# Filling a two-layer transformer pipeline: the order of the first pairs, the first modulation's load and the layer-1 scalars rearranged

## The edit

Loads: the sync queue waits for the first modulation's weights before it issues the second to fourth quarter of X; the second modulation's weights and the integer down weights are issued after the first modulation's have landed. ScalarE runs one dummy Exp (into `TBL`) after the first two `front_hT`. Pair 2: GpSimd normalises it before the subtraction of pair 0, TensorE transposes it ahead of the second modulation and projects it ahead of the first head sums, and the six `keep_clock` matmuls are split into two ahead of the head sums and four behind the folds. VectorE: `front_max(f)` moves behind `mid_p2` and `mid_p1` in step 0 too; `gates` is split by layer, layer 0's before the loop's first products and layer 1's in step 0. The layer-1 diagonals `DG`, `MIX` and `BQU` move from VectorE to ScalarE. GpSimd's cast of `WGU0` moves into step 0.

```diff
             sp.dma_start(X[:, 0:4, :], xv[:, 0:4, :]).then_inc(S("x_in0"), 16)
             sp.dma_start(CF[:, :], const_f).then_inc(s_cf, 16)
             sp.dma_start(WQKV0[:, :], wqkv0).then_inc(s_w0, 16)
+            sp.wait_ge(S("wmod_in0"), 16)
             for g in range(1, 4):
                 sp.dma_start(X[:, 4 * g:4 * g + 4, :], xv[:, 4 * g:4 * g + 4, :]).then_inc(S(f"x_in{g}"), 16)
             sp.dma_start(WGU0i[:, :], wgu0).then_inc(s_wi, 16)
...
             act.dma_start(CM[:, 0:1], c0).then_inc(s_c, 16)
             act.dma_start(CM[:, 1:2], c1).then_inc(s_c, 16)
             act.dma_start(WM[:, 0, :], wmod0).then_inc(S("wmod_in0"), 16)
+            act.wait_ge(s_c, 32)
+            nc.scalar.activation(SC[:, :], CM[:, :], ACT.Silu).then_inc(S("silu_c"), 1)
+            act.wait_ge(S("wmod_in0"), 16)
             act.dma_start(WM[:, 1, :], wmod1).then_inc(S("wmod_in1"), 16)
             act.dma_start(WD0i[:, :], wd0).then_inc(S("wd0_in"), 16)
-            act.wait_ge(s_c, 32)
-            nc.scalar.activation(SC[:, :], CM[:, :], ACT.Silu).then_inc(S("silu_c"), 1)
             def modulation(l):
                 act.wait_ge(S("mod_ps"), l + 1)
                 nc.scalar.activation(MOD[:, l, :], B[(7, 4)[l]][:, 0:6], ACT.Copy).then_inc(S("mod_sb"), 1)
...
                     nc.scalar.activation(WQT[:, c, :], B[1 + h][:, 128 * n:128 * n + 128], ACT.Identity,
                                          bias=BQU[:, c:c + 1]).then_inc(S("prep_sb"), 1)
+            def layer1_diag():
+                act.wait_ge(S("gate_ok"), 2)
+                act.wait_ge(s_w1, 128)
+                nc.scalar.activation(DG[:, 0, :], ident, ACT.Identity, scale=GT[:, 1, 1:2]).then_inc(S("diag"), 1)
+                nc.scalar.activation(DG[:, 1, :], ident, ACT.Identity, scale=GS1[:, :]).then_inc(S("diag"), 1)
+                nc.scalar.activation(DG[:, 2, :], ident, ACT.Identity, scale=GBO[:, :]).then_inc(S("diag"), 1)
+            def layer1_mix():
+                act.wait_ge(S("gate_ok"), 3)
+                nc.scalar.activation(MIX[:, :], ident, ACT.Identity, bias=ROWM[:, :], scale=ONEC[:, 1, 0:1])\
+                    .then_inc(S("mix"), 1)
+                nc.scalar.activation(BQU[:, :], BQC[:, :], ACT.Copy, scale=UNIT).then_inc(S("mix"), 1)
             front_hT(0)
             front_hT(1)
+            act.wait_ge(S("constants_set"), 2)
+            nc.scalar.activation(TBL[:, 0:1], minus_half[:, 0:1], ACT.Exp)
             front_qkv(0)
             front_qkv(1)
             front_exp(0)
             modulation(1)
+            front_hT(2)
             front_exp(1)
-            front_hT(2)
             mid_tvT(0, 0)
             mid_tvT(0, 1)
             act.wait_ge(S("gate_ok"), 1)
...
                 if a is not None:
                     mid_tvT(a, 0)
                     mid_tvT(a, 1)
+                if i == 0:
+                    layer1_diag()
                 if m is not None:
                     back_z2(m)
                     back_h2T(m)
                 if n is not None:
                     front_hT(n)
+                if i == 1:
+                    layer1_mix()
             for g in range(4):
...
                 nc.scalar.activation(Z3T[:, 512 * g:512 * g + 512], B[6 + g % 2][:, :], ACT.Copy)\
                     .then_inc(S("z3T"), 1)
                 if g == 0:
-                    act.wait_ge(S("bias_ok"), 1)
+                    act.wait_ge(S("mix"), 2)
                     weight_q(0)
                     weight_q(1)
             act.wait_ge(S("a_ps"), 1)
...
             front_qkv(0)
             front_qkv(1)
+            front(2)
             modulation(1)
-            front(2)
-            keep_clock(6)
+            front_qkv(2)
+            keep_clock(2)
             mid_sum_heads(0, 0)
             mid_sum_heads(0, 1)
             mid_fold(0, 0)
             mid_fold(0, 1)
+            keep_clock(4)
             for i in STEPS:
                 n, f, a, m, b, _ = lead(i)
-                if f is not None:
+                if f is not None and i > 0:
                     front_qkv(f)
                 if b is not None:
                     back_gu(b, 0)
...
                 dve.wait_ge(S("mod_sb"), l + 1)
                 V.tensor_scalar(ONEC[:, l, :], MOD[:, l, 1:5:3], 1.0, None, ALU.add).then_inc(S("one_c"), 1)
-            def gates():
-                link(V.tensor_scalar(GS[:, :, :], MOD[:, :, 2:6:3], 0.0, 2.0, ALU.is_ge, ALU.mult))
-                link(V.tensor_scalar(GS[:, :, :], GS[:, :, :], -1.0, None, ALU.add))
-                link(V.tensor_scalar(GA[:, :, :], MOD[:, :, 2:6:3], -1.0, None, ALU.mult))
-                link(V.tensor_tensor(GA[:, :, :], GA[:, :, :], MOD[:, :, 2:6:3], ALU.max))
-                link(V.tensor_scalar(GA[:, :, :], GA[:, :, :], 0.25, None, ALU.max))
-                V.tensor_tensor(GT[:, :, :], GA[:, :, :], GS[:, :, :], ALU.mult).then_inc(S("gate_ok"), 1)
-            def layer1_mix():
+            def gates(l):
+                g = MOD[:, l, 2:6:3]
+                link(V.tensor_scalar(GS[:, l, :], g, 0.0, 2.0, ALU.is_ge, ALU.mult))
+                link(V.tensor_scalar(GS[:, l, :], GS[:, l, :], -1.0, None, ALU.add))
+                link(V.tensor_scalar(GA[:, l, :], g, -1.0, None, ALU.mult))
+                link(V.tensor_tensor(GA[:, l, :], GA[:, l, :], g, ALU.max))
+                link(V.tensor_scalar(GA[:, l, :], GA[:, l, :], 0.25, None, ALU.max))
+                if l == 0:
+                    V.tensor_tensor(GT[:, l, :], GA[:, l, :], GS[:, l, :], ALU.mult).then_inc(S("gate_ok"), 1)
+            def layer1_scalars():
+                link(V.tensor_tensor(GT[:, 1, :], GA[:, 1, :], GS[:, 1, :], ALU.mult))
+                link(V.tensor_scalar(GS1[:, :], GT[:, 1, 0:1], SCALE1, None, ALU.mult))
+                dve.wait_ge(s_w1, 128)
+                V.tensor_scalar(GBO[:, :], GT[:, 1, 0:1], BO[:, 0:1], None, ALU.mult).then_inc(S("gate_ok"), 1)
                 dve.wait_ge(S("one_c"), 2)
                 link(V.scalar_tensor_tensor(out=ROWM[:, :], in0=ONEC[:, 1, 0:1], scalar=-SHIFT, in1=MOD[:, 1, 0:1],
                                             op0=ALU.mult, op1=ALU.add))
-                link(V.tensor_scalar(ROWM[:, :], ROWM[:, :], UNIT, None, ALU.mult))
-                V.tensor_scalar(MIX[:, :], ident, ONEC[:, 1, 0:1], ROWM[:, :], ALU.mult, ALU.add).then_inc(S("mix"), 1)
-                dve.wait_ge(s_w1, 128)
-                V.tensor_scalar(BQU[:, :], BQC[:, :], UNIT, None, ALU.mult).then_inc(S("bias_ok"), 1)
-                dve.wait_ge(S("gate_ok"), 1)
-                V.tensor_scalar(DG[:, 0, :], ident, GT[:, 1, 1:2], None, ALU.mult).then_inc(S("diag"), 1)
-                V.tensor_scalar(DG[:, 1, :], ident, GT[:, 1, 0:1], SCALE1, ALU.mult, ALU.mult).then_inc(S("diag"), 1)
-                V.tensor_scalar(DG[:, 2, :], ident, GT[:, 1, 0:1], BO[:, 0:1], ALU.mult, ALU.mult)\
-                    .then_inc(S("diag"), 1)
+                V.tensor_scalar(ROWM[:, :], ROWM[:, :], UNIT, None, ALU.mult).then_inc(S("gate_ok"), 1)
             def weight_kv(n):
                 cols = slice(512 * (n % 2), 512 * (n % 2) + 512)
...
             first_stats(0)
             one_plus(0)
             first_stats(1)
+            gates(0)
             first_stats(2)
             front_max(0)
             first_stats(3)
...
             mid_p1(0, 0)
             mid_p1(0, 1)
             front_sum(1)
-            one_plus(1)
-            gates()
             for i in STEPS:
                 n, f, a, m, b, c = lead(i)
-                if i == 0:
-                    front_max(f)
                 if m is not None:
                     mid_p2(m, 0)
                     mid_p2(m, 1)
                 if a is not None:
                     mid_p1(a, 0)
                     mid_p1(a, 1)
+                if f is not None:
+                    front_max(f)
                 if i == 0:
-                    layer1_mix()
-                if f is not None and i > 0:
-                    front_max(f)
+                    one_plus(1)
+                    gates(1)
+                    layer1_scalars()
                 if c is not None:
                     back_x2(c)
                     stats(c, 2, "x2", c + 1, "mv3")
...
             front_z(0)
             front_z(1)
             first_rstd(1)
+            front_z(2)
             front_sub(0)
+            first_rstd(2)
             front_sub(1)
             mid_p1(0, 0)
             mid_p1(0, 1)
             front_norm(0)
-            front_z(2)
-            first_rstd(2)
             first_rstd(3)
-            pool.wait_ge(s_wi, 16)
-            G.tensor_copy(WGU0[:, :], WGU0i[:, :]).then_inc(S("w0_cast"), 1)
             for i in STEPS:
                 n, f, a, m, b, c = lead(i)
                 if a is not None:
...
                     front_z(n)
                 if f is not None:
                     front_sub(f)
+                if i == 0:
+                    pool.wait_ge(s_wi, 16)
```

(4 more changed lines are left out.)

## What the kernel has to compute

```python
x = L0_attn_input_seq_embs                                   # (1, 2048, 128)
mod = (_silu(L0_c) @ L0_wmod).reshape(1, 6, 1, -1)
sa, ca, ga, sb, cb, gb = ...                                 # the six parts of mod
ga = (2 * (ga >= 0) - 1) * jnp.maximum(jnp.abs(ga), 0.25)    # gb alike
h = _layernorm(x, axis=-1) * (1 + ca) + sa
x = x + ga * _L0_attn_ref(h, W_Q, W_K, W_V)
    # Q, K, V = h @ W.T in 16 heads of 8; softmax of K over its 8 dims gives, for each token,
    # tran_V = sum over heads of softmax(K)[d,h] * V[h,e]  (8 x 8); out = softmax(Q) @ tran_V
h = _layernorm(x, axis=-1) * (1 + cb) + sb
x = x + gb * _L0_ffn_ref(h, w_gate, w_up, w_down)            # silu(gate) * up, hidden 384, int weights
# layer 1: the same frame with its own modulation L1_c, L1_wmod, linear attention without a softmax
# (16 heads of 64), and 8 experts of which each token takes 2, plus a shared one
```

## Where the time went without the edit

| | before |
|---|---|
| time, median of 3 (lowest to highest) | 302.46 us (300.72 to 303.37) |
| the profiled execution: its time, its span | 304.81 us, 303.0 us |
| busy: PE, DVE, POOL, ACT | 240.9, 179.5, 184.7, 116.4 us |
| 21 to 27 us: PE busy, granted TensorE clock (share of full speed) | 2.85 us of 6, 0.50 |
| 27 to 33 us: PE busy, DVE busy, granted clock | 5.65 and 0.00 us of 6, 0.73 |
| 45 to 60 us: PE busy, DVE busy, granted clock | 14.42 and 14.60 us of 15, 1.00 |

### Its profile

The page is one execution under the profiler, slowest core; times in us unless marked ns, Lnnn a source line. Parts: engine busy times, 40 slices in busy tenths (PEclk is TensorE's granted clock), DMA queues, the critical chain, the costliest instruction groups (busy, mean ns, idle before and its releaser), DMA issues.

```text
span 303.0 us, 4645 instructions
## 1 busy us (share of the span) xinstructions
PE 240.9 (79%) x1335; PEld 178.0 (59%) x1335; DVE 179.5 (59%) x563; ACT 116.4 (38%) x253; POOL 184.7 (61%) x281
## 2 busy tenths in 40 slices
PE   8838579979979999898769857899979897967400
PEld 3427468768778887596769326457546465443200
DVE  2373569984986886512561698476646663634505
ACT  1241247665674843334062470533333332332000
POOL 2468553998897883550180173777777777777530
PEclk9875989998997999999965797999999997999855
DMA  6997000000000000000000070222122122122177
GB/s 197 371 381 327 3 0 1 3 0 0 2 1 0 3 0 0 2 0 0 2 2 2 0 141 16 50 58 53 51 47 56 52 55 53 53 47 59 44 209 206
DMA packets 17144, 19.33 MB, mean 64 GB/s; under 512 B 2560, under 2 KB 14464, under 8 KB 16864
## 3 DMA queue, kind: packets, MB, share of 16 engines
q1 hardware_dynamic: 13904, 12.89, 13.5%
q0 software_dynamic: 2496, 5.16, 6.9%
q10 hardware_dynamic: 720, 0.98, 0.9%
HBM read 14.36 MB, written 4.67 MB: 63 GB/s over the span
## 4 chain that ended last, share of the span: by engine, by line
PE 39%; DVE 8%; DMA 8%; POOL 6%; issue 5%; ACT 2%; SPq 2%; POOLq 0%; DVEq 0%
PE bank L930 6%; PE bank L948 5%; DMA WM<-z_rows,GI 4%; PE bank L864 3%; PE bank L645 3%; PE bank L632 3%; POOL WM L1571 2%; PE bank L847 2%; DMA y_rows<-W,DI 2%; PE bank L833 2%; DVE P L1308 2%; PE bank L604 2%; PE bank L855 2%; DMA W1s<-y_rows 2%; SPq L272 2%
## 5 line engine op out<-in xcount | busy, mean ns | idle before, releaser
L1571 POOL DMA_INDIRECT WM<-z_rows,GI x39 | 37.9, 971 | 16.0 <-issue 7.3
L1579 POOL DMA_INDIRECT y_rows<-W,DI x39 | 38.4, 986 | 13.3 <-issue 8.2
L930 PE MATMUL bank<-WGU,W 128*128 x78 | 40.8, 607 | 0.0
L1362 DVE TENSOR_SCALAR W<-bank,WROW 128x128 f32<-128x128 f32 x39 | 13.7, 351 | 32.3 <-PE bank L948 22.4
L527 ACT ACTIVATE W<-bank 128x256 f32<-128x256 f32 x39 | 15.0, 383 | 44.1 <-PE bank L930 44.1
L948 PE MATMUL bank<-WD1g,A 128*128 x156 | 26.8, 295 | 2.1 <-DVE A L1355 2.1
L948 PEld LDWEIGHTS bank<-WD1g,A 128*128 128x128 f32 x156 | 20.9, 195 | 10.5 <-issue 9.2
L632 PE MATMUL bank<-H2T,WGU 128*128 128x256 f32 x96 | 24.4, 380 | 0.0
L922 PEld LDWEIGHTS bank<-CF,WM 128*128 128x128 f32 x39 | 5.5, 142 | 31.1 <-DMA WM<-z_rows,GI 25.9
L520 ACT ACTIVATE W<-bank,MOD,ONEC 128x128 f32<-128x128 f32 x39 | 17.7, 454 | 9.9 <-PE bank L922 9.9
L1417 POOL TENSOR_TENSOR RS<-VE,minus_half 128x2 f32<-128x2 f32 (+1 forms) x24 | 19.8, 825 | 2.0
(11 more groups left out here) (209 smaller groups left out, 551.4 us busy)
## 6 DMA issues: line engine op xcount, KB each, us to landing
WGU<-wgu_dram SPq DMA_DIRECT2D x1, 2048.0 KB, 10.5
W1s<-y_rows SPq DMA_DIRECT2D x6, 256.0 KB, 5.2
z_rows<-Z SPq DMA_DIRECT2D x4, 260.0 KB, 4.9
X<-x_in_dram SPq DMA_DIRECT2D x4, 256.0 KB, 8.7
WD<-wd_dram SPq DMA_DIRECT2D x1, 1024.0 KB, 11.3
out_dram<-X SPq DMA_DIRECT2D x4, 256.0 KB, 2.6
WM<-wmod_dram ACTq DMA_DIRECT2D x2, 384.0 KB, 7.0
WM<-z_rows,GI POOLq DMA_INDIRECT x39, 2.6
```

The source lines that it names most:

```text
L930: mm(B[2 + j % 2][:, :], XT[j % 3], w[:, bass.ds(e * (2 * FE), 2 * FE)], start=True, stop=True)\
L1571: G.indirect_dma_start(GX[j % GATHERS], None, z_dram.ap(), bass.IndirectOffsetOnAxis(GI[:, j:j + 1].bitcast(U32), 0))\
L1579: G.indirect_dma_start(y_dram.ap(), bass.IndirectOffsetOnAxis(DI[:, j:j + 1].bitcast(U32), 0), YX[j % SCATTERS], None).then_inc(S(f"scatte ...
```

## Measured

The edit saved 3.2% of the run time.

| | before | after |
|---|---|---|
| median (lowest to highest) | 302.91 us (300.72 to 304.14) | 292.94 us (291.86 to 294.74) |
| profiled execution: time, span | 304.81, 303.0 us | 293.35, 291.5 us |
| 21 to 27 us: PE busy, granted clock | 2.85 us, 0.50 | 5.67 us, 0.71 |
| 27 to 33 us: PE busy, DVE busy, granted clock | 5.65, 0.00 us, 0.73 | 2.68, 5.83 us, 1.00 |

The ratio is 0.968, with a 95% interval of 0.961 to 0.976: 10 us less by the medians, 11.5 us between the two profiled executions (that of before lay 1.9 us above its median).

A forecast was written before the change was run, and what follows sets the result against it. The order of TensorE's and VectorE's programs binds the fill, no engine being full: second product 8.5 us earlier, residual about 7.5, half a us given back, so about 7 of 302.46 us: 295.5 us, between 292.5 and 298.7.

The forecast's parts named there:

- The waits in the fill: TensorE's wait for pair 2 and VectorE's 8.39 us wait for its projection go; second product near 25.9 us instead of 34.45.
- The price of the table load: In the fill, a dummy Exp takes the 1.28 us table load off the path to the first Exp.
- From the second product to the residual: VectorE needed 5.5 us there; added maxima and layer 1's gates, less the diagonals, make it about 1 us more.
- What is given back behind the residual: ScalarE's diagonals ahead of the second normalisation give back about half a us.
- The running pipeline keeps its rate: Behind the fill the pipeline keeps its rate, leaving about 7 us of 302.46 gained.
- The loads of the first modulation: Loading the first modulation's weights early is worth nothing, since its matmuls start right behind the transposes.
- The held-back X: Later X loads should land in time; the strongest opposite case has them stall VectorE's statistics and later weights: 304.5 us.

## Review

### Why the prediction held, and where its sum was off

Predicted were 295.5 us, 7 less, in a range of 292.5 to 298.7; measured 292.94, 10 less. The direction, the range and the mechanism of the fill were right, but the point's nearness hides two errors of opposite sign. The fill gave 4.8 us where the sum had 7; by it alone the kernel would take about 298.1 us (an estimate, 302.91 less 4.8), near the upper end of the range. The rest came from a faster clock later on, for which the sum had no term: that much of the hit is luck.

**Main cause of the 10 us.** About half is the fill: pair 2, the third pair of tiles, is normalised, transposed and projected ahead of the first head sums, in time in which GpSimd and TensorE stood idle. With that alone put into the kernel before, the second pair's residual came at 45.85 us, against 50.55 before and 45.76 with the whole change; with all but that, at 50.95. Other traces of the same two programs up to there had it at 50.02, and at 45.42 and 48.01, so the fill's 4.8 us are 2.0 to 5.1 from trace to trace. The other half, 6.2 us between the two traces and about 5 by the medians, is TensorE's granted clock behind the fill: 1.6 us at the sixth pair and 4.5 us in layer 1, where a stretch of unchanged code, from the attention's residuals to the first gather of rows for the experts, took 38.00 us before and 33.51 after.

**The waits in the fill: right.** The prediction took out TensorE's wait for pair 2 and the keep-clock matmuls, and VectorE's wait of 8.39 us for pair 2's projection, and put the second product at 25.9 us; it came at 25.41. Putting the product ahead of the maxima on VectorE was worth little alone: with the whole change but pair 2's move the product came 4.0 us earlier and the second residual 0.4 us later, in a fill with a lower clock (0.50 between 12 and 18 us, 0.72 before). The price of the table load, 1.28 us in the sum, is not shown. The load did leave the path to the first Exp, which started at 17.04 us instead of 18.95, and the first products ended at 21.6 instead of 23.1. But with pair 2's move alone, and the load still ahead of it, the first Exp started at 17.05 us; both runs had a clock of 0.97 between 12 and 18 us, and the kernel before 0.72. So what the dummy Exp is worth is not shown. The head sums came early without that clock as well: at 22.03 and 22.68 us in two more traces of the changed kernel's fill at 0.72 there. In the profiled execution TensorE's program, not the products, set the head sums: the projection of pair 2 took 2.93 us at half clock and the keep-clock matmuls ended at 22.0 us, just ahead of the sums at 22.15.

**From the second product to the residual: mis-sized.** The prediction gave it 5.5 us and about 1 more; it took 8.2 (25.41 to 33.64). The bank that the residual reads was full at 29.7 us (29.08 and 0.62); from there VectorE was at the maxima of pair 2, 0.65 us, and at small operations, 3.2 us, and TensorE stood idle for 4.36 us until the residual was out. The row of small operations for layer 1's gates and scalars stands ahead of the residual in VectorE's program, and three of them were slow. VectorE and GpSimd of the changed kernel in that place, from the timeline:

```profile
30.55 0.15 DVE L1040 TENSOR_SCALAR GS<-MOD 128x2 f32<-128x2 f32 x1
30.64 0.63 POOL L1499 TENSOR_TENSOR S<-QKV,MX 128x256 f32<-128x256 f32 x1
30.74 0.56 DVE L1041 TENSOR_SCALAR GS<-GS 128x2 f32<-128x2 f32 x1
31.23 0.62 POOL L1502 TENSOR_TENSOR S<-QKV,MX 128x256 f32<-128x256 f32 x1
31.33 0.55 DVE L1042 TENSOR_SCALAR GA<-MOD 128x2 f32<-128x2 f32 x1
31.80 0.82 POOL L1549 CAST WGU<-WGU0i 128x768 f32<-128x768 int32 x1
...
31.91 0.72 DVE L1043 TENSOR_TENSOR GA<-GA,MOD 128x2 f32<-128x2 f32 x1
32.67 0.17 DVE L1044 TENSOR_SCALAR GA<-GA 128x2 f32<-128x2 f32 x1
```

Each of the three began while GpSimd was at a wide operation and ended with it: 0.55 to 0.72 us, for two elements a partition, where their neighbours take 0.15 to 0.17. That is 1.3 us. Not every wide operation does this: in the kernel before, one such operation fell into GpSimd's normalisation of a tile (24.15 us) and took 0.16 us. The Trainium skill, GPSIMD Engine Reference, section Specifications, says that GpSimd shares its interfaces to SBUF with VectorE and that they contend when VectorE runs in a two-port mode or reads two SBUF inputs. The trace agrees as far as the times go: the last of the three reads two inputs, and whether the others ran in such a mode it does not show.

**What is given back behind the residual: mis-sized.** The prediction gave back half a us for the diagonals, now on ScalarE; 1.5 us went. From the residual to the second normalisation it took 3.06 us before (39.94 to 43.00) and 4.58 after (33.64 to 38.22). The three diagonals held it up by 0.88 us (the first began at 37.34). The other 0.64 us come from the second head sums, which took 3.07 us where they had taken 1.96: the clock during them was 0.60 (34.07 to 37.20 us) and had been 0.97 (40.30 to 42.40). The fill's gain was 4.8 us, not 7.

**The running pipeline keeps its rate: right for the pairs, wrong for the clock.** From the second residual to the fifth it is 35.49 us before and 35.45 after. What the sum left out is that a shift can change the clock that later stretches are granted. From the fifth to the sixth residual it took 13.89 us before, with a clock of 0.70 from 90 to 94 us, and 12.25 after, at 1.00. In layer 1 the clock fell behind the same idle time in both: before, it then stood at its lower level (0.50, 1.2 of 2.4 GHz) from 5 to 22 us behind the attention's residuals, though TensorE was full for most of that; after, it was back at 1.00 from 9 us behind them on, and it fell once more from 20 to 23 us. Three runs show that this does not hang on one part of the change. Pair 2's move alone had the stretch at 33.29 us. The change without that move, with nothing gained in the fill, had it at 33.20. And the whole change, delayed in step 1 by matmuls whose result nobody reads so that layer 1 came 3.1 us later, took 37.97 us for it and 300.27 in all. That speaks for the moment at which the code runs, but not for the time since the start: the stretch was slow where it began at 144.55 us, in the delayed kernel, and fast where it began at 145.16, in the one without pair 2's move.

The Trainium skill, TensorE: Matmul & The Clock Gate, section What's actually happening, says of the window in which the chip looks at activity: "it's free-running — it doesn't reset when your kernel starts". That would fit the two stretches just named; none of the runs shows the window. The Trainium skill holds, in the same section, the penalty of the ramp, the time until the clock is first released, to be under 1% of a typical kernel's span. No run here measures that ramp alone; the late fall in layer 1 was worth 4.5 us of 303, 1.5%.

**The loads of the first modulation: worth nothing, as predicted.** Its result was copied at 11.17 us, at 11.10 before; TensorE starts its matmuls behind the transposes in both. The held-back X did not stall the statistics: those of the second quarter began at 11.46 us, at 11.38 before, behind the same modulation.

**Open.** Which moments let the clock come back early was not settled: filling layer 1's idle time in the kernel before only moved the fall by some six us and brought the stretch to 36.68 us. Nor was it settled what the parts other than pair 2's move add to the median: pair 2's move alone gave 295.83 us with runs from 293.49 to 299.98, and its profiled run, 293.49, is within 0.2 us of that of the whole change, 293.35. How the 10 us of the medians divide between fill and clock is not firm either: at a mean granted clock of 0.919 the kernel before took 296.33 us, and at 0.917 the changed one 294.74, one execution each.

### What to carry to other kernels

In a fill written by hand, look for the work of the next unit that stands behind a wait of the present one while its engine is idle: moving that was worth 4.8 us, and the rest of the change without it nothing in the fill, though at a lower clock. Then look at what stands ahead of the next thing that another engine waits for: here maxima and small operations for layer 1 kept a residual back by 3.8 us while TensorE waited for it; whether they can stand behind it was not tried. Follow the gain from event to event (same instruction, both traces) to see where it grows or shrinks; what appears in unchanged code under another granted clock hangs on timing, and the next edit can take it away: a delay of about 3 us did, with 4.5 us. Small operations on VectorE aren't always small beside a wide GpSimd operation (0.55 to 0.72 us here beside a subtraction and a cast, instead of 0.15 to 0.17), so they are best put where GpSimd is idle.

### What was not expected of the hardware

TensorE's clock stayed at its lower level from 156 to 168 us with TensorE busy 4.00 of every 4 us, and in the changed kernel, over the same code, it came back at 151 us, less than 4 us after it had fallen at 147. It also fell without a long idle time: at 159 us in the kernel before with layer 1's gap filled, where TensorE had been busy for 3.32 of the 4 us. Executions of one kernel differed with the mean granted clock: 296.23 us at 0.930 and 304.89 at 0.894 for the change without pair 2's move, 296.33 at 0.919 and 304.34 at 0.892 for the kernel before.
